# One gather in twenty of the attention's first pass replaced by a one-hot product over all nodes

**Trace summary.** How to read it: one execution, slowest core, us unless ns; L and a number is a source line. 1 busy time by engine, 2 the same in 40 slices (tenths; PEclk the granted TensorE clock), 3 DMA queues, 4 the chain that set the end, 5 groups by cost and what they waited for, 6 DMA issues and landing times.

```text
span 2169.2 us, 32334 instructions
## 1 busy us (share of the span) xinstructions
PE 1361.1 (63%) x8095; PEld 1147.3 (53%) x8096; DVE 1189.8 (55%) x2886; ACT 515.1 (24%) x1010; POOL 942.8 (43%) x964
## 2 busy tenths in 40 slices
PE   4554899986566666666528877589944444344445
PEld 2333788876454454545427764589933333333333
DVE  5755788856554444444588896687742233332234
ACT  1233333334111111111104875300011111111112
POOL 1000000003777777777806510100057777777773
PEclk9555899997655555555558998899955555555556
DMA  3112555523555555555514861024434333333332
GB/s 87 65 50 83 172 165 171 167 66 119 147 157 158 159 156 155 156 158 157 153 32 124 254 178 46 1 76 143 128 105 106 104 105 106 105 101 106 106 105 65
DMA packets 283027, 260.23 MB, mean 120 GB/s; under 512 B 34018, under 2 KB 260662, under 8 KB 282678
## 3 DMA queue, kind: packets, MB, share of 16 engines
q1 hardware_dynamic: 245846, 168.61, 25.6%
q0 software_dynamic: 37088, 90.44, 16.5%
HBM read 188.77 MB, written 70.15 MB: 119 GB/s over the span
## 4 chain that ended last, share of the span: by engine, by line
POOL 19%; PE 15%; issue 8%; DVE 7%; ACT 1%; POOLq 0%; DMA 0%; DVEq 0%; ACTq 0%
POOL gath L591 19%; PE ps L1965 5%; PE ps L1726 5%; DVE scratch L1192 1%; PE ps L1739 1%; PE ps L1944 1%; PE ps L1937 1%; DVE stat L698 1%; DVE qkv L417 0%; DVE key L1183 0%; PE ps L1928 0%; PE ps L1612 0%; DVE score L1192 0%; PE ps L1656 0%; DVE mv L701 0%
## 5 line engine op out<-in xcount | busy, mean ns | idle before, releaser
L591 POOL DMA_INDIRECT gath<-qv_rows,idx_stage x440 | 425.2, 966 | 641.0 <-DMA qv_rows<-qkv 507.3
L591 POOL DMA_INDIRECT gath<-h_rows,idx_stage x440 | 419.2, 953 | 357.9 <-DMA h_rows<-h 224.1
L1726 PE MATMUL ps<-onehot,gath 128*128 128x128 f32 x880 | 227.8, 441 | 329.3 <-DVE onehot L720 220.5
L1726 PEld LDWEIGHTS ps<-onehot,gath 128*128 128x128 f32 x880 | 195.9, 328 | 361.8 <-issue 361.8
L1394 DVE TENSOR_TENSOR gath<-gath 128x512 f32<-128x512 f32 x110 | 77.3, 702 | 389.1 <-DMA gath<-h_rows,idx_stage 389.1
L1875 PE MATMUL ps<-qkv,hT 128*128 x880 | 221.6, 432 | 83.8 <-ACT hT L1510 83.5
L720 DVE TENSOR_SCALAR onehot<-iota_node,dloc 128x128 f32<-128x128 f32 x1124 | 251.9, 295 | 19.3 <-PE ps L1726 17.0
L1875 PEld LDWEIGHTS ps<-qkv,hT 128*128 128x128 f32 x880 | 191.1, 320 | 124.7 <-issue 124.4
L1161 DVE TENSOR_TENSOR hT<-ps,gath 128x512 f32<-128x512 f32 x110 | 76.1, 692 | 270.6 <-issue 203.3
L1612 PE MATMUL ps<-ident,onehot 128*128 128x128 f32 x444 | 120.7, 426 | 125.8 <-DVE onehot L720 125.8
L1487 ACT ACTIVATE qkv<-ps 128x800 uint16 x152 | 127.2, 837 | 266.7 <-PE ps L1805 266.7
(11 more groups left out here) (295 smaller groups left out, 1702.0 us busy)
## 6 DMA issues: line engine op xcount, KB each, us to landing
gath<-sums_rows SPq DMA_DIRECT2D x200, 200.0 KB, 2.9
sums_rows<-qkv SPq DMA_DIRECT2D x152, 200.0 KB, 1.9
v_park<-gath SPq DMA_DIRECT2D x110, 256.0 KB, 3.2
gath<-v_park SPq DMA_DIRECT2D x110, 256.0 KB, 3.9
gath<-in_edge_attr SPq DMA_DIRECT2D x440, 64.0 KB
gath<-qv_rows,idx_stage POOLq DMA_INDIRECT x440
gath<-h_rows,idx_stage POOLq DMA_INDIRECT x440
qv_rows<-qkv SPq DMA_DIRECT2D x5, 640.0 KB, 3.5
```

The costliest lines, as they stand in the source:

```text
L591: pool.indirect_dma_start(gath[:, i, 0:width], None, table[:, :], bass.IndirectOffsetOnAxis(ap=idx_stage[:, j // RING, i:i + 1], axis=0)). ...
L1726: i = pe.matmul(acc[:, bass.DynSlice(at[u], P)], m if by_feature else o, o if by_feature else m, start=False, stop=False, skip_group_check ...
```

**Old kernel.**

| | us |
|---|---|
| measured, median of 3 | 2175.35 |
| profiled execution | 2171.2 |
| its span | 2169.2 |
| TensorE busy | 1361.1 (63%) |
| VectorE busy | 1189.8 (55%) |
| ScalarE busy | 515.1 (24%) |
| GpSimd busy | 942.8 (43%) |

**Computes.**

```python
q = (x @ Wq).reshape(n, H, D); k = (x @ Wk).reshape(n, H, D); v = (x @ Wv).reshape(n, H, D)
scores = jnp.einsum('ehd,ehd->eh', q[row], k[col]) / math.sqrt(D)
smax = jax.ops.segment_max(scores, col, num_segments=n)
exp = jnp.exp(scores - smax[col])
ssum = jax.ops.segment_sum(exp, col, num_segments=n)
alpha = exp / (ssum[col] + 1e-08)
out = jax.ops.segment_sum(v[row] * alpha[..., None], col, num_segments=n)
```

**Change tried.** In ten of the eleven loop bodies and in each of their two rounds of the ring, the last step of the last group isn't gathered (20 steps; the first body gathers all). In its place a row of 128 source numbers is spread over the partitions by a DMA, VectorE compares it with all 3200 node numbers, TensorE multiplies the 25 blocks of that one-hot with the q and v rows held in SBUF, six or seven blocks behind each of four groups, and ScalarE copies the result into the ring. The 20 rows of source numbers are made and stored before, in the first layer. Two semaphores have new names.

```diff
+EVERY = RING * U
+PICKS = 2 * (BODIES - 1)
+FIRST_PICK = UNROLL * U + EVERY - 1
...
+        pick_src_rows = sb("pick_src_rows", [PICKS, P])
+        pick_row = sb("pick_row", [P, 2, P])
+        node_of = sb("node_of", [P, NW])
...
+        pick_home = [scratch[:, i * NPAD:(i + 1) * NPAD] for i in range(2)]
+        pick_bank = [4 * BANK, 5 * BANK]
...
+        def picked_in(j, first):
+            return not first and j % RING == RING - 1
...
+                if r == AFTER_TABLES + 10:
+                    sp.wait_ge(sem("params_ready"), 5)
+                    sp.dma_start(pick_src[:, :], pick_src_rows[:, :]).then_inc(sem("table_stored"), 16)
+                    sp.wait_ge(sem("table_stored"), 16)
...
-            def park(k, j, first):
-                sp.wait_ge(sem(f"gathered{j % RING}"), all_gathered(0, k, j))
+            def park(k, j, first, last):
+                if not last and j % RING == RING - 2:
+                    n, place = (2 * k, 0) if j < RING else (2 * k + 1, 1)
+                    if not first:
+                        hold(sp, sem("selectors_made"), ROUNDS + n - 1, "sp")
+                    sp.dma_start(pick_row[:, place, :], pick_src[bass.DynSlice(n, 1), :].rearrange("a e -> (a e)").partition_broadcast(P)).then_inc(sem(f"pick_src_in{place}"), 16)
+                if picked_in(j, first):
+                    sp.wait_ge(sem("selection_copied"), ROUNDS + 2 * k - 1 + j // RING)
+                sp.wait_ge(sem(f"gathered{j % RING}"), attended(k, j))
...
-                    for u in range(U):
+                    for u in range(U - (phase == 0 and picked_in(j, first))):
...
+            def select_nodes(n, place, landed):
+
+                v.wait_ge(sem(f"pick_src_in{place}"), landed * 16)
+                v.tensor_tensor(pick_home[place].rearrange("p (b e) -> p b e", b=NW), pick_row[:, place, :].unsqueeze(1).to_broadcast([P, NW, P]),
+                                node_of[:, :].unsqueeze(2).to_broadcast([P, NW, P]), ALU.is_equal).then_inc(sem("selectors_made"), 1)
...
+                if picked_in(j, first):
+                    v.wait_ge(sem("selection_copied"), ROUNDS + 2 * k - 1 + j // RING)
...
+                if j == RING - 2 and not first:
+                    v.wait_ge(sem("selected"), ROUNDS + 2 * k - 2)
+                    select_nodes(2 * k - 1, 1, k)
+                if j == UNROLL - 2 and not last:
+                    if not first:
+                        v.wait_ge(sem("selected"), ROUNDS + 2 * k - 1)
+                    select_nodes(2 * k, 0, k + 1)
...
+                if j % RING == RING - 2 and not first:
+
+                    place = j // RING
+                    g = k * UNROLL + j + 1
+                    a.wait_ge(sem("selected"), ROUNDS + 2 * k - 1 + place)
+                    hold(a, sem("a_prod"), g + 1 - RING, "a")
+                    hold(a, sem(f"parked{RING - 1}"), (slot_uses(k, j + 1) - 1) * 16, "a")
+                    a.activation(gath[:, EVERY - 1, :], ps[:, pick_bank[place]:pick_bank[place] + 2 * D], ACT.Copy).then_inc(sem("selection_copied"), 1)
...
+                pe.wait_ge(sem("step_tables"), 4)
+                i = pe.matmul(ps[0:PICKS, B7:B7 + P], srcS[:, FIRST_PICK:NS:EVERY], ident[:, :], start=True, stop=True)
...
+            PICK_BLOCKS = {RING - 1: range(0, 6), 0: range(6, 12), 1: range(12, 18), 2: range(18, NW)}
+
+            def pick_nodes(n, place, blocks, first=False):
+
+                if blocks[0] == 0:
+                    pe.wait_ge(sem("selectors_made"), ROUNDS + n + 1)
+                    if not first:
+                        pe.wait_ge(sem("selection_copied"), ROUNDS + n - 1)
+                at = pick_bank[place]
+                for b in blocks:
+                    i = pe.matmul(ps[:, at:at + 2 * D], pick_home[place][:, b * P:(b + 1) * P], qkv3[:, b, 0:2 * D], start=b == 0, stop=b == NW - 1)
+                if blocks[-1] == NW - 1:
+                    i.then_inc(sem("selected"), 1)
...
+                if j < RING - 2 and not first:
+                    pick_nodes(2 * k - 2, 0, PICK_BLOCKS[j])
+                if RING - 1 <= j < UNROLL - 2 and not first:
+                    pick_nodes(2 * k - 1, 1, PICK_BLOCKS[j % RING])
+                if j == UNROLL - 1 and not last:
+                    pick_nodes(2 * k, 0, PICK_BLOCKS[j % RING], first)
```

More of the change, by code:

```diff
@@ L131, in gnn_kernel @@
         sums_rows = nc.dram_tensor("sums_rows", [ROUNDS * P, UW], U16, kind="Internal").ap()
+        pick_src = nc.dram_tensor("pick_src", [PICKS, P], F32, kind="Internal").ap()
         h3_rows = nc.dram_tensor("h3_rows", [NPAD, D], F32, kind="Internal").ap()
@@ L345, in over_groups, with over_attended, attended @@
                     halfway()
+        def over_attended(eng, body):
+            for j in range(UNROLL):
+                body(0, j, True, False)
+            with eng.Fori(1, BODIES - 1) as k:
+                for j in range(UNROLL):
+                    body(k, j, False, False)
+            for j in range(UNROLL):
+                body(BODIES - 1, j, False, True)
+        def picked_in(j, first):
+            return not first and j % RING == RING - 1
+        def attended(k, j):
+            if j % RING < RING - 1:
+                return all_gathered(0, k, j)
+            if isinstance(k, int) and k == 0:
+                return slot_uses(k, j) * 16 * U
+            return slot_uses(k, j) * 16 * (U - 1) + 2 * 16
         def odd_groups(k, j):
@@ L358, in all_gathered @@
         def all_gathered(phase, k, j):
-            return (slot_uses(k, j) + phase * (NG // RING)) * 16 * U
+            per_use, before = (U, 0) if phase == 0 or j % RING < RING - 1 else (U, -16 * PICKS)
+            return (slot_uses(k, j) + phase * (NG // RING)) * 16 * per_use + before
         def load_indices(eng, dst_in, src_in, done, cleared=None):
@@ L375, in gnn_kernel @@
         FIRST_LOADS = INDEX_LOADS + 16 * 2
-        CONSTS = 19
+        CONSTS = 20
         def sort_tiles(eng, half, body):
@@ L477, in _ @@
             for r in range(ROUNDS):
-                sp.wait_ge(sem("sums_copied"), r + 1)
+                sp.wait_ge(sem("selection_copied"), r + 1)
                 sp.dma_start(sums_rows[r * P:(r + 1) * P, :], stage_u16[r % STAGES_U]).then_inc(sem(f"sums_stored{r % STAGES_U}"), 16)
+                if r == AFTER_TABLES + 10:
+                    sp.wait_ge(sem("params_ready"), 5)
+                    sp.dma_start(pick_src[:, :], pick_src_rows[:, :]).then_inc(sem("table_stored"), 16)
+                    sp.wait_ge(sem("table_stored"), 16)
                 w, past = divmod(r - 1 - LATEST, WROUNDS)
@@ L485, in _ @@
             store_rows(qv_rows, qkv3, sem("qv_out"), 0, 2 * D)
-            def park(k, j, first):
-                sp.wait_ge(sem(f"gathered{j % RING}"), all_gathered(0, k, j))
+            def park(k, j, first, last):
[7 more added lines that the diff above has]
+                sp.wait_ge(sem(f"gathered{j % RING}"), attended(k, j))
                 sp.dma_start(v_park[bass.DynSlice((k * UNROLL + j) * P, P), :].rearrange("p (u f) -> p u f", u=U),
                              ring[j % RING]).then_inc(sem(f"parked{j % RING}"), 16)
-            over_groups(sp, park)
+            over_attended(sp, park)
             for j in range(RING):
@@ L574, in _ @@
             pool.iota(tile_id, [[P, NC5]], base=0, channel_multiplier=1, **imp).then_inc(sem("consts"), 1)
+            pool.iota(node_of[:, :], [[P, NW]], base=0, channel_multiplier=1, **imp).then_inc(sem("consts"), 1)
             pool.iota(window_no[:, :], [[1, NW]], base=0, channel_multiplier=0, **imp).then_inc(sem("consts"), 1)
@@ L578, in gather, with body @@
             def gather(phase, table, width, free_sem, parked=False):
-                def body(k, j, first):
+                def body(k, j, first, last):
                     g = k * UNROLL + j
@@ L593, in body @@
                                                 ).then_inc(sem(f"gathered{j % RING}"), 16)
-                over_groups(pool, body)
+                over_attended(pool, body)
             def sort_edges():
@@ L649, in _ @@
             pool.wait_ge(sem("step_tables"), 4)
-            pool.wait_ge(sem("table_stored"), 5 * 16)
+            pool.wait_ge(sem("table_stored"), 6 * 16)
             gather(0, qv_rows, 2 * D, sem("a_prod"), parked=True)
@@ L659, in by_node @@
                                             bass.IndirectOffsetOnAxis(ap=slot_row[:, w:w + 1], axis=0)).then_inc(picked, 16)
-            pool.wait_ge(sem("params_ready"), 4)
+            pool.wait_ge(sem("params_ready"), 5)
             pool.tensor_tensor(h[:, :, :], h[:, :, :], rows[:, 0:1, :].to_broadcast([P, NW, D]), ALU.add).then_inc(sem("biases_in"), 1)
@@ L676, in _ @@
             pool.tensor_tensor(w3(bufA), w3(bufA), rows[:, 3:4, :].to_broadcast([P, NW, D]), ALU.add).then_inc(sem("x1_bf2"), 1)
-            pool.wait_ge(sem("table_stored"), 10 * 16)
+            pool.wait_ge(sem("table_stored"), 11 * 16)
```

(37 more changed lines are left out.)

**Predicted.** The prediction took GpSimd's gathers to bound the attention's first pass, with TensorE's chain just level. Twenty gathers of 1.25 us would take off 25 us, most of it kept: 2156 us, range 2147 to 2200.

**Outcome.** Run time went up by 1.3%.

The kernel after takes 2203.08 us (median of 4 runs, 2200.50 to 2205.34), the kernel before 2174.96 us beside it: a ratio of 1.013, 95% interval 1.0112 to 1.0147. The change makes the kernel 28 us slower, by 1.3%.

What follows compares the result with a forecast made beforehand.

Steps and rivals of the forecast that it cites:

- the price of the comparison: Attention's first pass: 3.5 us on VectorE between reduce and next one-hot, so next transposes start 6 us after a product.
- 19 gathers of 1.25 us: GpSimd in the attention's first pass: five groups less one gather would take 23.75 us in place of 25.0.
- Twenty gathers of 1.25 us are worth 25 us: GpSimd, first pass: 20 x 1.25 = 25 us off the path that sets the end, if nothing else becomes the pace.
- The clock rises when TensorE is loaded: TensorE, first pass: from half clock towards the almost full clock needed for the full gain; at 0.95 a gain of 10 us.
- TensorE's chain of work for five groups: First pass: 6 us to the next transposes, then four rounds of 17.6 us at full clock, 23.6 us in all.
- The adverse case that the prediction named: First pass: clock in between or falling back, five groups 27 us, pass 40 us longer, 2215 us; slower overall had chance 0.31.

**Why the prediction was wrong.**

It forecast 2156 us in a range of 2147 to 2200 and a faster kernel; the kernel takes 2203.08 us and is 28 us slower.

- **The main cause: VectorE's comparison holds GpSimd's gather.** Each of the twenty 128x3200 comparisons reads two operands from SBUF and takes 3.48 us, longer than the 1.25 us from gather to gather, so a gather always starts beside it. That gather ends 0.8 us behind the comparison and takes 3.1 to 4.2 us in place of 0.95. Twenty of them cost 50 us on the engine that paces the pass (456.1 us of gathers against 405.9 without the hold); the twenty saved gathers give back 25. With the same comparison reading one operand from PSUM, all gathers beside it stay at 0.95 us and the kernel takes 2163.29 us, a ratio of 0.9952 to the kernel before. With the comparison alone added to the kernel before, it takes 2234.03 us, 60 us more for 21 comparisons.
- The Trainium skill, page "SBUF — State Buffer", section "Who interferes with whom", says that a VectorE instruction with two SBUF inputs contends with a GpSimd instruction that reads SBUF, and that one with at most one SBUF input does not, as long as it isn't in a 2-port performance mode. The traces of the comparison agree: 3.55 us for the gather with both operands in SBUF, 0.95 us with one in PSUM. The gather here takes its row numbers from SBUF.
- **The step that failed** was the price of the comparison. The prediction had its length right, 3.5 us, and charged it only to VectorE's own order, as a delay of the next one-hot and so of TensorE; on the gathers it put its effect at nothing, and gave no reason. It took GpSimd as 19 gathers of 1.25 us whatever VectorE did, 23.75 us for five groups. The trace has 26.35 us from the held gather at 812.19 us to the next, and 26.1 us on average over the last 17.
- The trace of the kernel before had the warning twice. The very instruction from which the prediction took the 3.5 us, a 128x3200 product of two SBUF operands, had held a gather to 3.95 us. And the median gather took 946 ns, but the longest 4588: it began at 567.44 us, 0.11 us behind the start of a 3.88 us comparison of two SBUF operands, and ended 0.82 us behind it. Timeline of the kernel before:

```profile
516.51 3.49 DVE L1079 TENSOR_TENSOR scratch<-qkv 128x3200 f32<-128x3200 f32 x1 [5.46 <-ACT qkv L1505]
516.90 3.95 POOL L591 DMA_INDIRECT gath<-qv_rows,idx_stage  x1 [0.30 <-issue]
...
567.33 3.88 DVE L979 TENSOR_TENSOR keep<-scratch 128x3583 bf16<-128x3583 f32 x1
567.44 4.59 POOL L591 DMA_INDIRECT gath<-qv_rows,idx_stage  x1 [0.30 <-issue]
...
571.39 3.89 DVE L985 TENSOR_REDUCE line_ends<-keep 128x1 f32<-128x3584 bf16 x1
572.33 0.95 POOL L591 DMA_INDIRECT gath<-qv_rows,idx_stage  x1 [0.30 <-issue]
```

  The reduce behind the comparison, just as long with one operand, held no gather.
- **Twenty gathers of 1.25 us are worth 25 us: right.** With the comparison cut to one block of the 25, all products kept, the kernel takes 2151.67 us, 22.7 us less than before.
- **The clock rises when TensorE is loaded: right.** TensorE was busy 50 to 67 us of 80 in place of 46 to 51, and its granted clock, 0.50 to 0.54 before, was 0.77 to 0.93 in 80 us stretches of the pass; where the comparison didn't hold the gathers it was 0.91 to 0.96 from 640 to 1040 us.
- **TensorE's chain of work for five groups (the comparison's delay, then four rounds of transposes, the new products and key products) is about level with GpSimd's 23.75 us: right.** Forecast were 23.6 us at full clock and 24.5 at 0.95; with one operand in PSUM it measured 23.9 at 0.94. This fits why that kernel gains 11 us and not 25: VectorE, behind TensorE, still has four groups' products to do when the last gather is out.
- **The adverse case that the prediction named was the wrong one:** a clock that stays in between and makes the pass 40 us longer. With 460 of the 500 products taken away the kernel took 2206.72 us, no less, at a clock of 0.56.

**What to carry to other kernels.**

Before VectorE work is put beside a stream of GpSimd gathers, ask where its operands lie: a 3.48 us comparison with two SBUF inputs made one gather 2.1 to 3.3 us longer, and the same one with an input in PSUM cost the gathers nothing. If PSUM has no room, cut the instruction shorter than the distance between two gathers: five instructions of 128x640 took the loss of the gathers from 50 to 13 us here, and brought the kernel back to the time before the change (ratio 1.0002), no further. And look at the longest instance of the instruction that paces a stage, not only its median, and at what ran beside it.

**What the runs showed of the hardware that was not expected.**

- A lead of some hundredths of a microsecond decides. In the last layer of the kernel before, a 128x512 add of two SBUF operands (0.69 us) stands beside a gather in nearly every group, and only 3 of 110 hold it. Timeline of that kernel:

```profile
1608.97 0.69 DVE L1394 TENSOR_TENSOR gath<-gath 128x512 f32<-128x512 f32 x1 [3.38 <-DMA gath<-h_rows,idx_stage]
1609.02 1.46 POOL L591 DMA_INDIRECT gath<-h_rows,idx_stage  x1 [0.30 <-issue]
...
2085.91 0.75 DVE L1394 TENSOR_TENSOR gath<-gath 128x512 f32<-128x512 f32 x1 [3.44 <-DMA gath<-h_rows,idx_stage]
2085.94 0.94 POOL L591 DMA_INDIRECT gath<-h_rows,idx_stage  x1 [0.30 <-issue]
```

  The add that starts 0.05 us ahead makes the gather 1.46 us long. With 0.03 us it doesn't, and is itself 0.06 us longer. Adds that start with the gather or behind it leave it at 0.94 us. In the seven traces of this case the border lies at a lead of 0.04 to 0.05 us, and how many of the 110 adds hold a gather goes from 3 to 38. To such an add the gather seems to be open only in its first moments, which fits its end 0.8 us behind a comparison; how it works inside was not tried. The page "SBUF — State Buffer" of the Trainium skill, section "Who interferes with whom", has it that issue order decides who blocks; these rows agree, except that the add with the lead of 0.03 us was the one to wait.
- One gather was longer beside an instruction with a single SBUF input, too. Timeline of the kernel before:

```profile
586.09 1.40 POOL L591 DMA_INDIRECT gath<-qv_rows,idx_stage  x1 [0.30 <-issue]
586.28 1.08 DVE L1144 TENSOR_SCALAR hT<-keep 128x3586 bf16<-128x3586 bf16 x1
```

  Beside this bf16 instruction with one SBUF input and constants the gather takes 1.40 us, though it started first; in the kernel with the operand in PSUM the two start 0.07 us apart and the gather takes 1.97. No run changes this instruction alone, so that it is the cause isn't shown.
- GpSimd holds VectorE too. Behind the gathers GpSimd makes two 128x3200 adds (6.4 and 6.9 us), and a 128x128 one-hot beside them that takes 0.3 us elsewhere takes 13.3. Timeline of the kernel after:

```profile
1099.74 6.42 POOL L707 TENSOR_TENSOR h<-h,rows 128x3200 f32<-128x3200 f32 x1
1099.82 13.29 DVE L764 TENSOR_SCALAR onehot<-iota_node,dloc 128x128 f32<-128x128 f32 x1
1106.11 6.92 POOL L708 TENSOR_TENSOR x<-x,rows 128x3200 f32<-128x3200 f32 x1
```

  In the kernel before the held instruction is the next one, a 128x448 comparison with a number, 9.98 us where it takes 0.38 in the kernel after. So any group that VectorE still has to do when GpSimd turns to its adds comes 13 us later. This is a cost that both kernels have. That the adds are the cause is read from the overlap; no run moves them.
